# Rows turned four blocks ahead, with two buffers of shifted copies, in a feature-interaction kernel

### Which function is being tuned?

```python
e = jnp.stack([tbl_f[ids[:, f]] for f in range(32)], axis=1)   # (1024, 32, 32)
def cin(x0, filters):                       # two filters, 128 outputs each
    prev, outs = x0, []
    for W in filters:
        z = jnp.einsum('bhd,bmd->bhmd', x0, prev)
        z = z.reshape(b, h * m, d)
        cur = relu(jnp.einsum('bpd,pn->bnd', z, W[0]))
        prev = cur
        outs.append(cur)
    return jnp.sum(jnp.concatenate(outs, axis=1), axis=-1)     # (1024, 256)
h = jnp.concatenate([cin(e, (filter_0, filter_1)), dense_ctx], axis=1)
h = relu(h @ W_top1 + b_top1)
h = relu(h @ W_top2 + b_top2)
y = h @ W_top3
```

### Which lines change?

Rows are turned four blocks ahead (quarter 13), not three (quarter 10). `rot` has two buffers instead of one, with one semaphore each, `turned` has four slots instead of two, `columns` has one buffer instead of two. SyncE issues the reads in another order: `rot`, then `last_hl`, then `base`; the reads of `rot` wait for the products of the block two before, and that of `base` for ScalarE's copy of the previous one. The copy of `base` into the PSUM bank is made three blocks ahead (quarter 14), not two (quarter 2). VectorE's join and sum of layer 2 move from quarters 4 and 5 to 5 and 11. `feat2` now lies in `pair_z`. The two low parts of the products are on GpSimd as before.

```diff
--- before.py
+++ after.py
@@ -46,8 +46,9 @@
 
 
 PE_AT = {"pairs_2": (12, 13, 14, 15, 15)}
-ACT_AT = {"cur_1": 1, "cur_high_1": 2, "base_2": 2, "pair_high_2": (6, 9), "fifth_high_3": 7, "rows_3": 12}
-DVE_AT = {"halve": (8, 2), "join": 4, "sum": 5, "multiply_2": (3, 4, 6, 7), "fifth_3": 6, "fifth_low_3": 9, "turn_3": 10, "fold": 15}
+ACT_AT = {"cur_1": 1, "cur_high_1": 2, "pair_high_2": (6, 9), "fifth_high_4": 7, "rows_4": 12, "base_3": 14}
+DVE_AT = {"halve": (8, 2), "join": 5, "sum": 11, "multiply_2": (3, 4, 6, 7), "fifth_4": 6,
+          "fifth_low_4": 10, "turn_4": 13, "fold": 15}
 POOL_AT = {"sum": 0, "cur_low_1": 3, "pair_low_2": (7, 10), "cur_sum_1": 14, "gather": (2, 6, 10, 13)}
 TURNED = 3 * F
 HALF_F = F // 2
@@ -72,10 +73,10 @@
         ids_now = sb("ids_now", [P, 2, F], I32)
         rows = sb("rows", [P, 2, 2 * F, D])
         fifth = sb("fifth", [P, HALF_F, D])
-        columns = sb("columns", [P, 2, 2, P])
+        columns = sb("columns", [P, 2, P])
         x_rows = sb("x_rows", [P, 8, F, DQ])
         base = sb("base", [P, COLS])
-        rot = sb("rot", [P, 4, COLS])
+        rot = sb("rot", [P, 2, 4, COLS])
         pair_z = sb("pair_z", [P, 4, COLS])
         pair_hi = sb("pair_hi", [P, 4, COLS], F32R)
         pair_lo = sb("pair_lo", [P, 4, COLS], F32R)
@@ -92,7 +93,6 @@
         run2 = sb("run2", [P, DQ, P])
         feat2_rows = sb("feat2_rows", [P, TILES, N])
         feat1 = sb("feat1", [P, B])
-        feat2 = sb("feat2", [P, B])
         w1_h = sb("w1_h", [P, 4, N], F32R)
         w1_l = sb("w1_l", [P, 4, N], F32R)
         w1_e = sb("w1_e", [P, N], F32R)
@@ -115,6 +115,7 @@
 
         scaled = work[:].rearrange("p (a g n) -> p a g n", a=DQ, g=GROUPS)
 
+        feat2 = pair_z[:, 0:2, :].rearrange("p c b -> p (c b)")
         h1 = work[:, 0:4 * B].rearrange("p (c b) -> p c b", c=4)
         h2 = work[:, 4 * B:6 * B].rearrange("p (c b) -> p c b", c=2)
         y_row = work[0:1, 6 * B:7 * B]
@@ -133,7 +134,7 @@
         gathered = [sem("gathered_even"), sem("gathered_odd")]
         fifth_made, fifth_hi, fifth_lo = sem("fifth_made"), sem("fifth_hi"), sem("fifth_lo")
         columns_made, turned_out, x_rows_ready = sem("columns_made"), sem("turned_out"), sem("x_rows_ready")
-        base_in, rot_in, last_in, base_ready = sem("base_in"), [sem(f"rot{a}_in") for a in range(4)], [sem("last_even_in"), sem("last_odd_in")], sem("base_ready")
+        base_in, rot_in, last_in, base_ready = sem("base_in"), [sem("rot_even_in"), sem("rot_odd_in")], [sem("last_even_in"), sem("last_odd_in")], sem("base_ready")
         paired = sem("paired")
         pair_hi_ready = sem("pair_hi_ready")
         pair_lo_ready = [sem("pair_lo0_ready"), sem("pair_lo1_ready")]
@@ -159,7 +160,7 @@
 
         def run_steps(engine, step, unroll, first, last):
 
-            for i in range(-3, first):
+            for i in range(-4, first):
                 step(i, i, False)
             with engine.Fori(first // unroll, last // unroll) as q:
                 for r in range(unroll):
@@ -188,25 +189,27 @@
                 return bass.AP(turned.tensor, (slot * TURNED + first) * COLS,
                                [[step, copies], [COLS, F], [1, count]])
 
-            def write_columns(k, slot):
+            def write_columns(k):
 
                 sp.wait_ge(columns_made, k + 1)
                 for n in range(3):
-                    sp.dma_start(rows_from(slot, F * n, 4, P, P), columns[:, slot, n // 2, :]).then_inc(turned_out, 16)
-
-            def read_columns(k, slot):
+                    sp.dma_start(rows_from(k % 4, F * n, 4, P, P), columns[:, n // 2, :]).then_inc(turned_out, 16)
+
+            def read_columns(k):
 
                 sp.wait_ge(turned_out, 48 * (k + 1))
+                wait_count(sp, paired, 4 * (k - 1))
+                for a in range(4):
+                    sp.dma_start(rot[:, k % 2, a, :], rows_from(k % 4, 4 * a, 4, COLS, COLS)).then_inc(rot_in[k % 2], 16)
                 wait_count(sp, pair_used, 3 * (k - 1))
-                sp.dma_start(last_hl[:, slot, :].bitcast(F32), rows_from(slot, 2 * F, 2, 0, COLS)).then_inc(last_in[slot], 16)
-                wait_count(sp, paired, 4 * k)
-                sp.dma_start(base[:], rows_from(slot, 0, 4, 0, COLS)).then_inc(base_in, 16)
-                for a in range(4):
-                    sp.dma_start(rot[:, a, :], rows_from(slot, 4 * a, 4, COLS, COLS)).then_inc(rot_in[a], 16)
+                sp.dma_start(last_hl[:, k % 2, :].bitcast(F32), rows_from(k % 4, 2 * F, 2, 0, COLS)
+                             ).then_inc(last_in[k % 2], 16)
+                wait_count(sp, base_ready, k)
+                sp.dma_start(base[:], rows_from(k % 4, 0, 4, 0, COLS)).then_inc(base_in, 16)
 
             for k in range(BLOCKS):
-                write_columns(k, k % 2)
-                read_columns(k, k % 2)
+                write_columns(k)
+                read_columns(k)
             sp.wait_ge(top_act, 7)
             sp.wait_ge(top_dve, 7)
             sp.dma_start(out, y_row).then_inc(y_out, 16)
@@ -253,8 +256,8 @@
                                    ).then_inc(scaled_summed, 1)
 
             def step(i, r, inner):
-                tile_ahead = (r + 11) // PER_TILE
-                parity, group = tile_ahead % 2, (r + 3) % PER_TILE
+                tile_ahead = (r + 12) // PER_TILE
+                parity, group = tile_ahead % 2, (r + 4) % PER_TILE
                 fetch = inner or tile_ahead < TILES
                 t = (i - r) // PER_TILE + tile_ahead if inner else tile_ahead
                 if fetch and group == 0:
@@ -341,24 +344,24 @@
                 mul.then_inc(group_scaled, 1)
 
             def step(i, r, inner):
-                k3, tile3 = r + 3, (r + 3) // PER_TILE
-                d0 = DQ * (k3 % PER_TILE)
+                k4, tile4 = r + 4, (r + 4) // PER_TILE
+                d0 = DQ * (k4 % PER_TILE)
                 for q in range(QUARTERS):
                     scale_group(i, r, inner, q)
-                    if q == ACT_AT["base_2"] and has(i, inner, 2):
-                        act.wait_ge(base_in, 16 * (i + 3))
-                        wait_count(act, paired, 4 * (i + 2))
+                    if q == ACT_AT["base_3"] and has(i, inner, 3):
+                        act.wait_ge(base_in, 16 * (i + 4))
+                        wait_count(act, paired, 4 * (i + 3))
                         act.activation(bank[:, BASE, :], base[:], ACT.Copy).then_inc(base_ready, 1)
...
-                    if q == ACT_AT["rows_3"] and has(i, inner, 3):
-                        act.wait_ge(gathered[tile3 % 2], (i - r) * F + 16 * F * (tile3 // 2 + 1) if inner
-                                    else 16 * F * (tile3 // 2 + 1))
-                        wait_count(act, chained, 4 * GROUPS * DQ * (i - 4))
-                        act.activation(x_rows[:, k3 % 8, :, :], rows[:, tile3 % 2, 0:F, d0:d0 + DQ],
+                    if q == ACT_AT["rows_4"] and has(i, inner, 4):
+                        act.wait_ge(gathered[tile4 % 2], (i - r) * F + 16 * F * (tile4 // 2 + 1) if inner
+                                    else 16 * F * (tile4 // 2 + 1))
+                        wait_count(act, chained, 4 * GROUPS * DQ * (i - 3))
+                        act.activation(x_rows[:, k4 % 8, :, :], rows[:, tile4 % 2, 0:F, d0:d0 + DQ],
                                        ACT.Copy).then_inc(x_rows_ready, 1)
                     if q == ACT_AT["cur_1"] and has(i, inner, 1):
                         act.wait_ge(pair_used, 3 * (i + 1) + 3)
@@ -414,40 +417,40 @@
             def pair_mul(i, r, inner, ahead, a):
 
                 if has(i, inner, ahead):
-                    dve.wait_ge(rot_in[a], 16 * (i + ahead + 1))
                     if a == 0:
+                        dve.wait_ge(rot_in[(r + ahead) % 2], 32 * (i + ahead - (r + ahead) % 2) + 64)
                         dve.wait_ge(base_ready, i + ahead + 1)
 
                     wait_count(dve, pair_used, 3 * (i + ahead - 1) + a // 2 + 1)
-                    dve.tensor_tensor(pair_z[:, a, :], rot[:, a, :], bank[:, BASE, :], ALU.mult).then_inc(paired, 1)
+                    dve.tensor_tensor(pair_z[:, a, :], rot[:, (r + ahead) % 2, a, :], bank[:, BASE, :], ALU.mult).then_inc(paired, 1)
 
...
             def turn_rows(i, r, inner):
 
-                if has(i, inner, 3):
-                    tile3, d0 = (r + 3) // PER_TILE, DQ * ((r + 3) % PER_TILE)
-                    if (r + 3) % PER_TILE == 0:
-                        dve.wait_ge(fifth_lo, tiles_before(i, r, inner, 3) + 1)
-                    wait_count(dve, turned_out, 48 * (i + 2))
-                    dve.transpose(columns[:, (r + 3) % 2].rearrange("p h (d b) -> p h d b", d=DQ),
-                                  rows[:, tile3 % 2, :, d0:d0 + DQ].rearrange("p (h f) d -> p h d f", h=2)
+                if has(i, inner, 4):
+                    tile4, d0 = (r + 4) // PER_TILE, DQ * ((r + 4) % PER_TILE)
+                    if (r + 4) % PER_TILE == 0:
```

(37 more changed lines are left out.)

### Where does the old version spend its time?

How to read it: one execution, slowest core, us unless ns; L and a number is a source line. 1 busy time by engine, 2 the same in 40 slices (tenths; PEclk the granted TensorE clock), 3 DMA queues, 4 the chain that set the end, 5 groups by cost and what they waited for, 6 DMA issues and landing times.

```text
span 2455.6 us, 32594 instructions
## 1 busy us (share of the span) xinstructions
PE 1903.7 (78%) x7080; PEld 1392.9 (57%) x7080; DVE 1609.2 (66%) x4741; ACT 1397.3 (57%) x4502; POOL 1314.8 (54%) x1036
## 2 busy tenths in 40 slices
PE   0478778778878878777778878887787887887799
PEld 0256556556556556555655656655565665665573
DVE  1147767667666766776776776776676676676684
ACT  1366555555656556566565655655565665665670
POOL 6455555555655555555555555655565554444440
PEclk9989889899899999899888998989989999898999
DMA  2244444444444444444444444444444444444440
GB/s 86 82 115 108 98 111 101 101 114 99 109 112 102 102 105 111 95 109 111 96 105 110 106 97 111 106 102 112 95 107 111 108 104 98 110 103 100 106 87 9
DMA packets 118515, 248.69 MB, mean 101 GB/s; under 512 B 10945, under 2 KB 39873, under 8 KB 118242
## 3 DMA queue, kind: packets, MB, share of 16 engines
q0 software_dynamic: 45056, 138.44, 29.7%
q1 hardware_dynamic: 73314, 108.97, 13.4%
HBM read 100.57 MB, written 12.59 MB: 46 GB/s over the span
## 4 chain that ended last, share of the span: by engine, by line
DMA 54%; DVE 13%; SPq 13%; PE 10%; issue 7%; POOL 1%; DVEq 1%; ACT 0%
DMA rot<-turned 45%; DMA turned<-columns 9%; DVE chain L472 8%; SPq L205 6%; PE bank L580 3%; SPq L195 3%; PE bank L581 3%; PE bank L582 2%; SPq L203 2%; DVE columns L449 2%; DVE run L506 1%; SPq L201 1%; POOL rows L226 1%; PE bank L651 1%; DVE halves L484 1%
## 5 line engine op out<-in xcount | busy, mean ns | idle before, releaser
L339 ACT ACTIVATE work<-bank,x_rows 128x128 f32<-128x128 f32 x4096 | 1164.4, 376 | 586.4 <-PE bank L582 575.9
L580 PE MATMUL bank<-w_h,cur_h 128*128 128x512 f32 x2048 | 906.2, 442 | 454.6 <-DVE chain L472 323.0
L472 DVE SCALAR_TENSOR_TENSOR chain<-bank,x_rows,chain 128x128 f32<-128x128 f32 x3072 | 856.9, 341 | 218.0 <-PE bank L582 212.7
L581 PE MATMUL bank<-w_h,cur_l 128*128 128x512 f32 x2048 | 854.1, 417 | 0.0
L582 PE MATMUL bank<-w_l,cur_h 128*128 128x512 f32 x2048 | 852.6, 416 | 0.0
L580 PEld LDWEIGHTS bank<-w_h,cur_h 128*128 128x128 f32 x2048 | 415.4, 203 | 712.3 <-DVE chain L472 458.1
L238 POOL TENSOR_TENSOR pair_lo<-pair_z,pair_hi 128x1024 fp32r<-128x1024 f32 x128 | 310.1, 2423 | 501.1 <-ACT pair_hi L318 378.1
L582 PEld LDWEIGHTS bank<-w_l,cur_h 128*128 128x128 f32 x2048 | 417.7, 204 | 97.1
L422 DVE TENSOR_TENSOR pair_z<-rot,bank 128x512 f32<-128x512 f32 x256 | 174.8, 683 | 446.1 <-DMA rot<-turned 444.7
L581 PEld LDWEIGHTS bank<-w_h,cur_l 128*128 128x128 f32 x2048 | 419.7, 205 | 74.7
L252 POOL TENSOR_TENSOR scaled_sum<-work 128x512 f32<-128x512 f32 x256 | 351.6, 1373 | 180.4 <-ACT work L339 159.2
(11 more groups left out here) (53 smaller groups left out, 663.9 us busy)
## 6 DMA issues: line engine op xcount, KB each, us to landing
work<-work POOLq DMA_DIRECT2D x256, 512.0 KB, 6.0
rot<-turned SPq DMA_DIRECT2D x256, 256.0 KB
base<-turned SPq DMA_DIRECT2D x64, 256.0 KB
turned<-columns SPq DMA_DIRECT2D x192, 64.0 KB
last_hl<-turned SPq DMA_DIRECT2D x64, 128.0 KB
rows<-tbl,ids_now POOLq DMA_INDIRECT x256, 4.7
work<-w SPq DMA_DIRECT2D x1, 2048.0 KB, 9.9
wt_sb<-wt SPq DMA_DIRECT2D x2, 512.0 KB, 8.7
```

The source lines that it names most:

```text
L339: mul = act.activation(scaled[:, d, g, N * j:N * j + N], bank[:, U_SCALED + g % 2, N * j:N * j + N], ACT.Copy, scale=x_rows[:, r % 8, f, d ...
L472: dve.scalar_tensor_tensor(chain[:, d, j, :], bank[:, U_CHAINED + g % 2, N * j:N * j + N], x_rows[:, slot % 8, GROUP * (GROUPS + g) + j, d ...
L580: pe.matmul(acc, wh, hi, start=start, stop=False)
L581: pe.matmul(acc, wl, hi, start=False, stop=False)
```

### How fast was the old version?

| what | value |
|---|---|
| median time | 2457.11 us |
| the profiled execution: time / span | 2457.53 us / 2455.6 us |
| mean granted TensorE clock | 0.916 |
| TensorE busy | 1903.7 us (78%) |
| VectorE busy | 1609.2 us (66%) |
| ScalarE busy | 1397.3 us (57%) |
| GpSimd busy | 1314.8 us (54%) |
| queue of SyncE (q1): packets, MB, share of 16 engines | 73314, 108.97 MB, 13.4% |
| queue of GpSimd (q0): packets, MB, share of 16 engines | 45056, 138.44 MB, 29.7% |

### What did the forecast say?

The prediction took the loop of turn, write, read, multiply as setting the pace: span 2455.6 less 444.7 us rot wait gives 2011, less 60 for the clock, plus 20 for queue and banks, about 1970 us, between 1890 and 2080.

### What happened to the run time?

Run time went down by 8.1%.

The changed kernel takes 2259.11 us (median of 4 runs, 2253.58 to 2260.90) against 2458.08 us for the kernel before (4 runs): a ratio of 0.919, 95% interval 0.916 to 0.921. It is faster, but by 199 us and not by the 487 us that were predicted.

The account below looks back on a forecast made before the run.

Parts of the forecast that it names:

- Most of the rot wait should go, and the separate wait for base with it.: VectorE's 444.7 us idle ahead of the multiplications, nearly all on the transfer into rot, mostly goes; so does base's wait.
- The 41 us of room against a trip of 33.3 us: Turn in quarter 13 to first multiplication two steps on: 22 quarters, 41 us at a 30 us step; slow trip 33.3.
- I put 20 us back: 20 us added for one queue's 1.7 MB per block beside folding transfers, and ScalarE's and VectorE's extras stalling two-deep banks.
- 60 us of matmul time back: On TensorE, busy 1904 us at mean clock 0.916: fewer long idles keep the clock up, saving 60 us.
- The way to the other side: SyncE queue stays pacemaker, 33 us trips stretch past 38 us without block overlap: about 2480 us; chance of slower 0.03.

### Why was the prediction wrong?

The direction was right and the size was not: 1970 us was forecast, between 1890 and 2080, and 2259 us was measured.

**The main cause of what was measured.** The change gives the trip of a block's rows through DRAM more time and lets the reads be issued sooner, so VectorE no longer waits for the shifted copies. It gains only 199 us because the transfers themselves, in one queue, on four of the 16 DMA engines and beside GpSimd's folding transfers (which add one half of the scaled groups onto the other) on the same engines, take up the whole step of about 33 us. A read of 4 copies by 32 rows ran on four engines (26% of the 16 busy while the reads ran alone, at 102 GB/s). With the same bytes in transfers of 32 partitions, on all engines, the changed kernel took 1887 us; with the reads as they were and the folding transfers left out it took 1912 us, and a block's reads some 19 us instead of 31. What holds the time at 2259 us is thus worth 372 us, or about 362 us once one takes off the 10 us by which the kernel before, too, was faster beside the later runs.

**"Most of the rot wait should go, and the separate wait for base with it."** The first half held: VectorE's 444.7 us of idle time ahead of the products, until the shifted copies had landed, fell to none. The second failed: ScalarE's wait for base rose from 130.5 to 438.7 us. The prediction counted 22 quarters of room (a quarter is a sixteenth of a step) for everything that is read, but base is copied 17 quarters after its turn and was put last in the queue. That was not the cause, though: with base read first the kernel took 2252 us and the wait was back at rot, 367.9 us; with base copied four quarters later it took 2259 us, with 304.0 us of wait at the copy and 145.6 us behind it at the products. When the time stays and the wait only moves with the order, it belongs to the transfers.

**The 41 us of room against a trip of 33.3 us.** The prediction set the time between the turn of a block's rows and their first use, 41 us, against the slow trip of the kernel before. This was a comparison of latencies, and the trip was taken as fixed. It lengthened to 38.5 us: SyncE waited 337.1 us in all for its writes to land, where it had waited 189.8 us, since they now queue behind the reads of the block before, and a folding transfer took 8.6 us from issue to landing, where it had taken 6.0. A trip may overlap the next, but the queue's work may not: the reads take about 31 us of queue, from their issue at 1201.3 to the landing at 1232.2. With base read first the step was still 32.6 us.

**"I put 20 us back" for the queue, the folds and the two-deep banks.** This is the step that failed, and the term that was mis-sized. The sum started from 2011 us, the span before less the wait for rot, gave 60 us back for the clock and put 20 us on for the queue, the folding transfers and the waits for PSUM banks. Measured are 2259 us, 248 us above the 2011 us; as TensorE busy fell by 13 us and not by 60, some 260 us stand where the prediction had 20. No row was given for the 20 us. The queue's share on the page before, 13.4%, looks light. Held against four engines it is 54%, and with the 29.7% of the other queue, which uses all 16, about 83% on each of those four; after the change 60% + 32% = 92%. That sum is a warning, not an exact limit: with two of the four copies left out it is still 48% + 40% = 88%, and the kernel took 1893 us.

**"60 us of matmul time back" by the clock.** In the changed kernel hardly any: TensorE busy fell by 13 us and the granted clock rose from 0.916 to 0.927, as an idle stretch in each step remains. Once the waits were truly gone (reads split) the clock was 0.990 and TensorE busy 1763 us, 141 us less than before. The mechanism was there and larger than estimated. But while the queue sets the step, matmul time given back buys nothing: with base read first TensorE was busy 1814 us, 77 us less than in the changed kernel, and the time was 2252 us against 2259.

**The way to the other side.** As its strongest rival the prediction named SyncE's queue as a pacemaker with trips of over 38 us each, "with no overlap between blocks", and 2480 us. The queue is the pacemaker, and the trip that was followed in the profile after (1193.67 to 1232.21 us) did become 38.5 us, but trips overlap a little: the next write was issued 6 us before the last read landed. So a step costs about 33 us, not 38.

**Which part of the gain belongs to what.** With split reads and none of the change, the kernel took 1943 us; with both, 1887 us. So the whole change is worth 199 us on crowded transfers and 56 us on free ones. How the 199 us divide between the earlier turn, the second buffer, the other order and the moved join and sum of layer 2 was not tried.

### What carries over to other kernels?

When a wait for a transfer is to be hidden by starting it earlier, first ask whether the transfer has a length or a rate: add up what the queue does in one step and set it against the step you hope for. A queue's share of 16 engines misleads if its transfers run on few of them; look at a stretch in which it moves alone, and if the share stands at 4/16, as it did here (26%), try splitting each transfer by partitions, as here one of 4 copies by 32 rows into four of 32 rows on 32 partitions. In this kernel that edit was worth more on its own (505 us) than the whole rescheduling (199 us).

### What did the runs show of the hardware?

Reads cut into 22 transfers of 64 KB a block were faster, not slower, than the same bytes in six of 128 and 256 KB (1887 us against 2259): the median SyncE issue took 0.42 us for 64 KB against 0.54 us for 256 KB, and the whole set of reads was issued in 12.5 us of a step. A crowded queue shows on the issuing engine: with base read first SyncE spent 15.46 us in three issues that took 1.65 to 1.83 us with the reads split; that the queue was full then is my reading of it. And contention on some of the engines is enough: the folds spread over all 16 (while they run, the DMA view of the changed kernel at 1202 to 1206 us shows 90% and more of the 16 engines busy) and take 30% to 32% with the gathers, yet they slow reads that sit on four of them until these pace the kernel. Without them the same four-engine reads held about 102 GB/s and the kernel took 1912 us.
